# One exponential tile of 16 in every half unit of the attention made on VectorE

### What is the reference?

```python
def _L0_attn_ref(x, Wq, Wk, Wv, Wo, lq1, lk1, lq2, lk2, ln_g, ln_b):
    q = (x @ Wq).reshape(b, n, 2 * H, D).transpose(0, 2, 1, 3) * D ** (-0.5)
    k = (x @ Wk).reshape(b, n, 2 * H, D).transpose(0, 2, 1, 3)
    v = (x @ Wv).reshape(b, n, H, 2 * D).transpose(0, 2, 1, 3)
    scores = jnp.einsum('bhqd,bhkd->bhqk', q, k)
    attn = jax.nn.softmax(scores, axis=-1).reshape(b, H, 2, n, n)
    lam = jnp.exp(jnp.sum(lq1 * lk1)) - jnp.exp(jnp.sum(lq2 * lk2)) + lam_init
    w_diff = attn[:, :, 0] - lam * attn[:, :, 1]
    o = jnp.einsum('bhqk,bhkd->bhqd', w_diff, v)
    ...
```

### What was edited?

The last key tile of every half unit (tile 15) is no longer given to ScalarE. Its scores are made second in the half unit's order (0, 15, 1, ... 14), and VectorE reads them from PSUM and computes the exponential as a power of two (rounding by a large constant and a shift of the integer into the exponent) times a polynomial in the rest, in nine operations of 128 x 1024 after the reading one: three of one tensor (one of them the shift) and six of two. Between them stand the copy and the normalisation of the half unit before. The queries are scaled by another factor so that scores come in units of the series, and ScalarE's exponential has a scale that takes it out again. The value product of tiles 14 and 15 waits for VectorE's tile, the totals are made two at a time after two value products in place of one after each of four, and VectorE's loops are unrolled.

```diff
+VEC_EVERY = 2
+VEC_HALVES = (0, 1)
 SAFE = 64.0
+KAPPA = 17.0 / 64.0
+LN2 = 0.6931471805599453
+Q_SCALE = D ** -0.5 / LN2 * KAPPA
+E_SCALE = LN2 / KAPPA
+ROUND = 1.5 * 2.0 ** 23 + 127.0
+SERIES = (1.0000001192092896, 2.609494209289551, 3.4046552181243896, 2.9617831707000732, 1.943744421005249)
...
-                    act.mul(parts[Q][:, c % 2, 0, :], ps_q[c % 2][:], D ** -0.5).then_inc(q_high, 1)
+                    act.mul(parts[Q][:, c % 2, 0, :], ps_q[c % 2][:], Q_SCALE).then_inc(q_high, 1)
...
+            def order(half):
+
+                return [0, VEC_KT] + list(range(1, VEC_KT)) if by_vector(half) else list(range(KT))
...
+                    for kt in (2 * kp, 2 * kp + 1):
+                        if kt == VEC_KT and by_vector(half):
+                            pe.wait_ge(vec_done, vec_before[half] + 1)
+                        else:
+                            n = group(half, kt)
+                            pe.wait_ge(exp_done[n % BUFS], n // BUFS + 1)
...
-                    half, part = (v - KP - 1) // KP, (v - KP - 1) % KP
+                    half, part = (v - KP - 1) // KP, 2 * ((v - KP - 1) % KP)
                     if half >= 0 and part < 4:
                         totals(half, part)
+                        totals(half, part + 1)
...
+                for half in range(HALVES):
+                    for kt in order(half):
+                        scores(half, kt)
+                        while last_group(v) <= group(half, kt) - LAG:
+                            values_and_totals(v)
+                            v += 1
...
+                    act.activation(prob[:, m % RING, :, :].rearrange("p a n -> p (a n)"),
+                                   ps_s[:, 2 * (n % BUFS):2 * (n % BUFS) + 2, :].rearrange("p a n -> p (a n)"),
+                                   ACT.Exp, scale=E_SCALE).then_inc(exp_done[n % BUFS], 1)
...
+                vc = Chain(dve, vec_chain)
+
+                def take(half):
+
+                    n = group(half, VEC_KT)
+                    buf = n % BUFS
+                    dve.wait_ge(scores_ready[buf], n // BUFS + 1)
+                    dve.tensor_scalar(rest_2[:], ps_s[:, 2 * buf:2 * buf + 2, :].rearrange("p a n -> p (a n)"),
+                                      -126.0 * KAPPA, None, ALU.max).then_inc(exp_done[buf], 1)
+                    dve.wait_ge(exp_done[buf], n // BUFS + 1)
+
+                def split():
+
+                    vc(dve.tensor_scalar(power[:], rest_2[:], 1.0 / KAPPA, ROUND, ALU.mult, ALU.add))
+                    vc(dve.tensor_scalar(series[:], power[:], ROUND, KAPPA, ALU.subtract, ALU.mult))
+                    vc(dve.tensor_tensor(rest_2[:], rest_2[:], series[:], ALU.subtract))
+                    vc(dve.tensor_scalar(power[:].bitcast(I32), power[:].bitcast(I32), 23, None, ALU.logical_shift_left))
+
+                def horner(k):
+
+                    vc(dve.scalar_tensor_tensor(series[:], rest_2[:] if k == 4 else series[:], SERIES[k], rest_2[:],
+                                                ALU.add, ALU.mult))
+
+                def put(half):
+
+                    dve.scalar_tensor_tensor(vec_prob[:, vec_before[half] % 2, :, :].rearrange("p a n -> p (a n)"), series[:],
+                                             SERIES[0], power[:], ALU.add, ALU.mult).then_inc(vec_done, 1)
+
+                def half_unit(half):
+
+                    if half == HALVES:
+                        evacuate(half - 1)
+                        variance(half - 1)
+                        normalise(half - 1)
+                    elif by_vector(half):
+                        take(half)
+                        if half:
+                            evacuate(half - 1)
+                        split()
+                        horner(4)
+                        horner(3)
+                        if half:
+                            variance(half - 1)
+                        horner(2)
+                        if half:
+                            normalise(half - 1)
+                        horner(1)
+                        put(half)
...
+                for half in range(HALVES + 1):
+                    half_unit(half)
+                    if half == HALVES // 2 + 1:
+                        key_norms()
+                    if half == HALVES // 2 + 2:
+                        mean_sizes()
+                    if half == HALVES // 2 + 3:
+                        output_means()
+                    if half == HALVES // 2 + 4:
+                        query_means()
+                    if half == HALVES // 2 + 5:
+                        up_signs()
+                    if half == HALVES // 2 + 6:
+                        down_signs()
+                    if half == HALVES // 2 + 7:
+                        scaled_keys()
```

More of the change, by code:

```diff
@@ L43 @@
 KT = 16
-WIDTHS = [2] * 32
-WIDE = 2
 BUFS = 3
@@ L276, in attention_layer @@
         vts = sbt("vts", [P, 2, KT, VW], F32)
-        prob = sbt("prob", [P, RING, WIDE, 512], F32)
+        prob = sbt("prob", [P, RING, 2, 512], F32)
+        vec_prob = sbt("vec_prob", [P, 2, 2, 512], F32)
+        power = sbt("power", [P, 1024], F32)
+        rest_2 = sbt("rest_2", [P, 1024], F32)
+        series = sbt("series", [P, 1024], F32)
         raw_w = sbt("raw_w", [P, 6 * KF, P], F32)
@@ L496, in remainder @@
                         dve.wait_ge(k_low, c - 1)
-                    dve.scalar_tensor_tensor(rest[Q][:, c % 2, :], ps_q[c % 2][:], D ** -0.5, parts[Q][:, c % 2, 0, :],
+                    dve.scalar_tensor_tensor(rest[Q][:, c % 2, :], ps_q[c % 2][:], Q_SCALE, parts[Q][:, c % 2, 0, :],
                                              ALU.mult, ALU.subtract).then_inc(q_rest, 1)
@@ L675, in pt @@
                 return pctx.enter_context(nc.psum_tensor(name, shape, dt))
-            ps_s = pt("ps_s", [P, BUFS * WIDE, 512], F32)
+            ps_s = pt("ps_s", [P, BUFS * 2, 512], F32)
             ps_o = pt("ps_o", [P, 2, 512], F32)
@@ L695, in attention_layer @@
             from_one = sem("from_one")
+            vec_chain = sem("vec_chain")
+            vec_done = sem("vec_done")
             NU = 2 * H
-            GROUPS_U = len(WIDTHS)
-            FIRST = [sum(WIDTHS[:g]) for g in range(GROUPS_U)]
             HALVES = B * NU * 2
@@ L702, in attention_layer, with by_vector, group, exp_index @@
             Q_LOADS, K_LOADS, V_LOADS = 16 * 8, 16 * 6, 16 * 4
[L704 to L708, removed]
+            VEC_KT = KT - 1
+            def by_vector(half):
+                return half % VEC_EVERY in VEC_HALVES
+            vec_before = [sum(by_vector(g) for g in range(half)) for half in range(HALVES + 1)]
+            def order(half):
+                return [0, VEC_KT] + list(range(1, VEC_KT)) if by_vector(half) else list(range(KT))
+            def group(half, kt):
+                return KT * half + order(half).index(kt)
+            def exp_index(half, kt):
+                return KT * half - vec_before[half] + kt
             @block.sync
@@ L746, in _, with scores @@
             def _(pe):
-                def scores(n):
-                    U, g = n // GROUPS_U, n % GROUPS_U
+                def scores(half, kt):
+                    U, r, n = half // 2, half % 2, group(half, kt)
                     hd, qp, hp, buf = U // 2, U % 2, (U // 2) % 2, n % BUFS
-                    if g == 0:
+                    if n % (2 * KT) == 0:
                         pe.wait_ge(q_in[qp], Q_LOADS * (hd + 1))
@@ L756, in scores @@
                         pe.wait_ge(exp_done[buf], n // BUFS)
-                    for x in range(WIDTHS[g]):
-                        r, kt, i = (FIRST[g] + x) // 32, (FIRST[g] + x) // 2 % KT, (FIRST[g] + x) % 2
+                    for i in range(2):
                         rows = slice(ROW * i, ROW * (i + 1))
-                        last = pe.matmul(ps_s[:, buf * WIDE + x, :], kts[rows, hp, kt * P:(kt + 1) * P],
+                        last = pe.matmul(ps_s[:, 2 * buf + i, :], kts[rows, hp, kt * P:(kt + 1) * P],
                                          qts[rows, qp, r * 512:(r + 1) * 512], start=True, stop=True)
@@ L764, in values @@
                 def values(v):
-                    U, r, kp = v // (2 * KP), v // KP % 2, v % KP
+                    half, kp = v // KP, v % KP
+                    U, r = half // 2, half % 2
                     qp, hp = U % 2, (U // 2) % 2
@@ L771, in values @@
                         pe.wait_ge(read[r], ONE + U)
-                    n, x = group_of(4 * v + 3)
-                    pe.wait_ge(exp_done[n % BUFS], n // BUFS + 1)
+                    for kt in (2 * kp, 2 * kp + 1):
[4 more added lines that the diff above has]
+                            pe.wait_ge(exp_done[n % BUFS], n // BUFS + 1)
                     for j in range(4):
                         kt, i = 2 * kp + j // 2, j % 2
-                        n, x = group_of(4 * v + j)
-                        mm = pe.matmul(ps_o[VW * j:VW * (j + 1), r, :], vts[:, hp, kt, :], prob[:, n % RING, x, :],
```

(53 more changed lines are left out.)

### Where does the old version spend its time?

One profiled execution on the slowest core, in us unless ns is written; L12 is line 12 of the kernel. 1 busy time (PEld: TensorE's weight loads), 2 busy tenths in 40 slices (PEclk: granted clock), 3 DMA queues, 4 the chain that ended last, 5 costly groups with the idle time before them and its releaser, 6 DMA issues. The chain is left out here.

```text
span 1683.2 us, 26269 instructions
## 1 busy us (share of the span) xinstructions
PE 1422.7 (85%) x9107; PEld 531.5 (32%) x9107; DVE 717.2 (43%) x1823; ACT 1348.7 (80%) x1565; POOL 464.6 (28%) x457
## 2 busy tenths in 40 slices
PE   5479999999999999999999997564555648999996
PEld 3212222222222222222222222443224523444442
DVE  6412111222212123222121122576855759888886
ACT  2489999999999999999999995563499625566664
POOL 6400000000000010000000001583633515666665
PEclk8789999999999999999999998896777759999998
DMA  3402000000000010000100002000000036565560
GB/s 86 130 26 54 19 19 11 24 18 8 21 18 21 9 24 19 10 20 19 23 6 24 18 6 80 1 1 1 0 0 0 1 67 149 120 136 123 119 130 21
DMA packets 75792, 66.63 MB, mean 40 GB/s; under 512 B 38134, under 2 KB 53238, under 8 KB 75286
## 3 DMA queue, kind: packets, MB, share of 16 engines
q1 hardware_dynamic: 74764, 64.52, 16.1%
q10 hardware_dynamic: 912, 0.57, 0.1%
HBM read 53.62 MB, written 9.31 MB: 37 GB/s over the span
## 5 line engine op out<-in xcount | busy, mean ns | idle before, releaser
L825 ACT ACTIVATE prob<-ps_s 128x1024 f32<-128x1024 f32 x1024 | 938.9, 1392 | 2.1 <-PE ps_s L760 2.1
L777 PE MATMUL ps_o<-prob,vts 128*32 128x512 f32 x4096 | 546.4, 605 | 0.8 <-ACT prob L825 0.8
L760 PE MATMUL ps_s<-qts,kts 64*128 64x512 bf16 x2048 | 354.7, 385 | 28.1 <-POOLq L964 4.4
L961 POOL TENSOR_TENSOR ors<-ovar,minus_half 128x4 f32<-128x4 f32 x64 | 64.6, 1009 | 878.5 <-DVE ovar L868 878.5
L848 DVE RECIPROCAL rec<-ps_o 128x8 f32<-128x8 f32 x64 | 13.2, 207 | 555.0 <-PE ps_o L791 555.0
L760 PEld LDWEIGHTS ps_s<-qts,kts 64*128 64x128 bf16 x2048 | 96.3, 93 | 338.2 <-ACT prob L825 302.7
L2137 POOL TENSOR_TENSOR d_all<-s_sb,d_all 128x512 f16<-128x512 f32 x136 | 165.1, 1216 | 128.0 <-ACT d_all L1703 128.0
L791 PEld LDWEIGHTS ps_o<-sel_sb,stack 128*128 128x128 f32 x512 | 75.9, 188 | 213.1 <-issue 211.3
L1770 ACT ACTIVATE s_sb<-py_w,g_scale 128x512 f32<-128x512 f32 x136 | 93.2, 686 | 58.2 <-PE py_w L1550 57.2
L1703 ACT CAST d_all<-s_sb 128x512 f16<-128x512 f32 x136 | 83.4, 613 | 63.2 <-DVE s_sb L2018 62.1
L777 PEld LDWEIGHTS ps_o<-prob,vts 128*32 128x32 f32 x4096 | 80.6, 108 | 143.4 <-issue 141.4
(11 more groups left out here) (299 smaller groups left out, 1661.4 us busy)
## 6 DMA issues: line engine op xcount, KB each, us to landing
d_all<-w_by_expert SPq DMA_DIRECT2D x64, 512.0 KB, 8.0
q_by_part<-q_parts SPq DMA_DIRECT2D x8, 384.0 KB, 2.7
k_by_part<-k_parts SPq DMA_DIRECT2D x8, 384.0 KB, 3.0
kts<-k_by_part SPq DMA_DIRECT2D x32, 96.0 KB
qts<-q_by_part SPq DMA_DIRECT2D x64, 48.0 KB
xs<-in_x SPq DMA_DIRECT2D x8, 256.0 KB, 5.6
kts<-k_by_part SPq DMA_DIRECT2D x32, 64.0 KB
qts<-q_by_part SPq DMA_DIRECT2D x64, 32.0 KB
```

The lines of the kernel that those rows point to most:

```text
L760: last = pe.matmul(ps_s[:, buf * WIDE + x, :], kts[rows, hp, kt * P:(kt + 1) * P], qts[rows, qp, r * 512:(r + 1) * 512], start=True, stop= ...
L777: mm = pe.matmul(ps_o[VW * j:VW * (j + 1), r, :], vts[:, hp, kt, :], prob[:, n % RING, x, :], start=(kp == 0), stop=(kp == KP - 1))
L825: act.activation(prob[:, n % RING, 0:WIDTHS[g], :].rearrange("p a n -> p (a n)"), ps_s[:, buf * WIDE:buf * WIDE + WIDTHS[g], :].rearrange( ...
L961: pool.tensor_tensor(ors[:], ovar[:], minus_half[:], ALU.pow).then_inc(ors_ready, 1)
```

### How long did it take before?

| | before |
|---|---|
| time, median of 3 runs | 1685.01 us (1683.98 to 1685.37) |
| the profiled execution: its own time, its span | 1684.98 us, 1683.2 us |
| busy in the span: PE, DVE, ACT, POOL | 1422.7, 717.2, 1348.7, 464.6 us |
| busy from 400 to 800 us: PE, DVE, ACT, POOL | 390.09, 91.85, 400.00, 29.33 us |
| granted TensorE clock from 400 to 800 us | 1.00 of full speed |

### What happened to the run time?

New time over old: 1.0151, so slower.

| | before | changed |
|---|---|---|
| time, median | 1684.51 us (1683.98 to 1685.37, 4 runs) | 1708.7 us (1707.63 to 1711.44, 4 runs) |
| ratio | | 1.0151, 95% interval 1.0138 to 1.0164 |
| the profiled execution, its span | 1684.98, 1683.2 us | 1707.63, 1705.8 us |
| busy in the span: PE, DVE, ACT, POOL | 1422.7, 717.2, 1348.7, 464.6 us | 1398.1, 1376.0, 1308.3, 523.1 us |

A forecast was written before the change was run, and what follows sets the result against it. The prediction took VectorE's chain, 14.4 us per half unit against 14.67 before, to bound the attention: 17 us won over 64 half units, 13 us lost to weight preparations, so -4 us, or 1681 us, range 1665 to 1710.

The forecast's parts named there:

- VectorE would become the limit: Attention half unit: VectorE's chain sums to 14.4 us, under 14.67 of before, above ScalarE's 13.76; 64 win about 17 us.
- the normalisation's term: VectorE's half unit: normalisation of the half unit before takes 2.56 us, from 661.24 to 664.90 less 1.13 idle.
- The rest of the chain: VectorE's half unit: 1.26 PSUM read, 0.73 output copy, 3 x 0.77, 6 x 1.26 us, gaps of 0.03 between operations.
- the named danger: VectorE's series: integer shift misses the double rate; period 14.9 us, kernel about 1712 us; slower in all had 0.39.
- The danger named beside it: VectorE waits half a microsecond per half unit for last value product or totals; 14.9 us, about 1712; slower had 0.39.
- The floor behind the chain: Attention, were VectorE free: ScalarE's 15 exponentials need 13.76 us; two close value products eat 0.2 to 0.3 us per half unit.
- the 58 us that the removed tiles seemed worth at most: Attention, were VectorE free: 64 of 1024 tiles off ScalarE lose up to 0.9 us per half unit, 58 in all.
- The seven preparations of weights for later layers: VectorE between half units 33 and 39: about 13 us, free before, now lies on the limiting engine.

The follow-up runs named there:

- second set of runs: The changed kernel timed once more, by turns on one chip with the same kernel without its seven weight preparations: 1713.79 us, ratio 1.0171 to before.

### Why the prediction had the wrong sign

The forecast was 1681 us, with a chance of 0.44 for faster; measured were 1708.7 us, and 1713.8 in a second set of runs. The range of 1665 to 1710 held the first, near its upper end.

That VectorE would become the limit was right. The forecast was that its chain, eleven long operations and the normalisation of the half unit before, and no longer ScalarE, would set the period of a half unit. With everything unchanged but seven of the exponential's nine operations left out on VectorE (the tile then holds no exponentials), the kernel took 1665.9 us and the period fell from 14.94 to 14.33 us.

The step that failed is the normalisation's term, 2.56 us "less 1.13 idle": the wait for GpSimd's power before its last multiplication was put at nothing, and no reason was given. The new order does place a series operation of 1.22 us there, longer than the 1.01 us that the power took before. But beside that operation the power took 1.91 us, so VectorE stood still for 0.97 us in every half unit, 62.4 us in all. This is the main cause of the result. With that multiplication moved behind one more series operation the wait was gone and the kernel took 1669.7 us in place of 1708.7, 0.8% faster than before the change. With the power put beside the reading of PSUM it took 1.01 us again, and the kernel 1670.2 us. Not all of the 0.97 us came back, as the next limit stands 0.6 us below: the period went from 14.94 to 14.33 us.

The rest of the chain was sized too long, which hid part of the miss. The sum was 14.4 us; measured were 14.95, of which 0.97 and 0.22 us are waits, so the work is 13.76 us (by chance the same figure as ScalarE's 15 exponentials). One-tensor operations at 1024 elements took 0.69 us, not 0.74 (the integer shift too, whose slower form had been the named danger), and where two neighbours do not depend on each other the next starts up to 0.1 us before the end of the last by the records. The danger named beside it, half a microsecond of waiting for TensorE, came as 0.22 us. These two dangers had been priced at a period of 14.9 us and a time of 1712 us. The kernel came out near both numbers, but by the wait for GpSimd, which was not among them; that agreement is luck.

The floor behind the chain was set too low. It was put at the 13.76 us of ScalarE's 15 exponentials plus 0.2 to 0.3 us for the value products that follow each other closely. With VectorE's wait cured in either of the two ways, and with its chain cut short, the period was 14.33 us, 0.57 above 13.76. By the trace with the short chain, about 0.40 us of this stand behind the last value product, where ScalarE waits 0.29 us for scores (1.32 us from one exponential's end to the next, in place of 0.92), 0.14 us at the exponential ahead of it (1.06 us) and 0.05 us behind the second pair of totals (0.97 us). The other twelve came every 0.92 us, as before the change. So of the 58 us that the removed tiles seemed worth at most, this order of work can give 22 (64 times 14.67 less 14.33). That another order of scores and value products would win the rest was not tried.

The seven preparations of weights for later layers, which stand on VectorE between half units, were sized rightly: 13 us forecast, 15 us between the changed kernel and the same without them, timed by turns on one chip (1713.8 and 1698.6 us). The seven periods with preparations sum to 119.8 us in the changed kernel's trace, 15 us above seven ordinary ones. Before the change they cost nothing: every period there was 14.67 us after the first. With the normalisation's last multiplication moved, the seven periods still took 112.0 us, 12 above seven of 14.33; only with the short chain were they nearly hidden, at 101.7 us.

Put together for the attention: 56 ordinary periods at 0.27 us more are 15 us, the seven with preparations (119.8 us) are 17 us over seven of before (102.7), 32 us in all, and the stage grew from 944.7 to 976.6 us. The time grew by only 24 us in the first set of runs because the stages before and after the attention vary by some microseconds from run to run (86.7 to 93.1 and 140.1 to 146.2 us over the profiles); in the second set it grew by 30.3 us.

### What carries over to other kernels?

When a nearly idle engine is given a long chain, list every other engine that it hands something to and waits for inside the chain, and price that partner beside the new operations, not beside the idle engine of before: here a power of four elements a partition nearly doubled, and its wait cost about 40 us of the time (1708.7 against 1669.7 us). Give a round trip through another engine two long operations to hide behind, not one. Work that was free in the slack of an engine (here 13 to 15 us of preparations) has to be booked in full once that engine limits, and the gain to hope for ends at the next limit, which is measured by cutting the chain short.

### What did the runs show of the hardware?

GpSimd's operation on 128 x 4 elements took 1.01 us alone or beside a VectorE operation that reads PSUM (issued 0.17 us after its start), and 1.91 us when issued 0.17 us after the start of a VectorE operation with two SBUF inputs; it ended 0.86 us after that operation, as if it had stood still while the other ran. The two neighbours differ both in where they read and in how many tensors they read; these runs do not separate the two. The Trainium skill, page "SBUF — State Buffer", section "Who interferes with whom", says that a VectorE instruction with two SBUF inputs contends with a GpSimd instruction that reads SBUF, and that one with at most one SBUF input, outside the two-port modes, does not; the traces agree with both halves (1.91 and 1.01 us). The same section says of the two-port modes that the second to issue blocks fully until the first is done. In the other direction no such hold was seen for two SBUF inputs: with two such VectorE operations in a row the second started 1.08 us after the power, ran beside its last 0.83 us and took 1.23 us, like any other.

VectorE's one-tensor operations on 1024 f32 elements from SBUF took 0.69 us, an int32 shift included, against 1.22 us for two tensors or for PSUM. The Trainium skill, page "VectorE: DVE Perf Modes", section "The perf-mode tier table (the rule you actually need)", says that f32 `tensor_scalar` runs at twice the rate in SBUF and `tensor_tensor` does not; the trace agrees (0.69 and 1.22 us).
